# Work moved across the seams of the stages of a fused float32 network: experts begun inside the cross-attention's last row, gate by quarters, input norm of the convolution inside the top-k stage, the encoder's first queries ahead of its residuals

### Which function is being tuned?

```python
...
# block 2, cross-attention with 16 heads, ends in
out = jnp.einsum('bhij,bjhd->bihd', attn, v)
return out.reshape(B, NQ, IN_DIM) @ Wo.T + bo
...
# block 3, eight experts, two of them weighted per token
scores = xf @ W_gate + b_gate
topk_val, topk_idx = jax.lax.top_k(scores, TOP_K)
w = jnp.einsum('nk,nke->ne', topk_val, onehot)
h = jax.nn.relu(jnp.einsum('nd,edh->neh', xf, W1) + b1)
y = jnp.einsum('neh,ehd->ned', h, W2) + b2
out = jnp.einsum('ned,ne->nd', y, w)
...
# block 4, an encoder of four layers: attention, norm, feed-forward, norm
...
# block 5
scores = jnp.where(vision_mask[:, None, None, :], scores, -jnp.inf)
topv, topi = jax.lax.top_k(scores, K_TOP)          # 32 of 375, 4 heads
...
c_t = jnp.einsum('btg,bgd->btd', attn_mean, V)
x = layernorm(x_text, g_norm_in, b_norm_in)
scale_in, shift_in = jnp.split(c_t @ W_film_in + b_film_in, 2, axis=-1)
x = x * (1.0 + mod_gate * scale_in) + mod_gate * shift_in
y = s4d(x, log_dt, A_re, A_im, C_re, C_im, D_skip)  # a causal convolution
```

### What was edited?

- The shared bank of the cross-attention also serves the gate (one product for each quarter) and the turning of its weights; gate, top two and norm of the first three quarters are done between slots of the attention, with the statistics and the application of a norm apart.
- The expert steps begin when the last scores have been reduced; the last row's remaining steps (`tail`) are done one at a time between them. The experts' outputs of two rows share a bank, so each wait on that bank is for the pair.
- In the expert stage the norm of a quarter is applied after the next quarter's first expert.
- In the encoder the residuals are turned after the first query, key and value products, and the bias adds are spread over three steps.
- In block 5 the statistics of the input norm are taken at the start, GpSimd applies norm, gain and bias during the top-k stage into free memory, and the first four FiLM products are placed around the last row's context products.

```diff
         kg_high = sb("kg_high", [P, 2, KC, KHIGH, NS], pool=xat)
...
+        gate_m = sb("gate_m", [P, QB, 8], pool=moe)
+        gate_p = sb("gate_p", [P, QB, 8], pool=moe)
         gate_w = sb("gate_w", [P, B, E8], pool=moe)
-        gate_wt = sb("gate_wt", [E8, TOK], pool=moe)
+        gate_wt = q_s[0:E8, 1, :]
         moe_small = sb("moe_small", [P, KC * E8], pool=moe)
         moe_b2 = sb("moe_b2", [E8, D], pool=moe)
-        h_t = sb("h_t", [P, 2, KC, QT], pool=moe)
+        h_t = q_s[:, 0, :].rearrange("p (z k n) -> p z k n", z=2, k=KC)
         moe.close()
+        xat.close()
 
...
+        flat_f = XF[:, :, :].rearrange("p k n -> p (k n)")
+        xn_rows = [flat_f[0:T, 4 * D * q:4 * D * (q + 1)] for q in range(3)] + [
+            flat_f[0:T, 12 * D:14 * D], wc[0:T, 5362:5362 + 2 * D]]
+        xn_rows = [r.rearrange("t (i d) -> t i d", d=D) for r in xn_rows]
+        XN_AT = [(b // QB, b % QB) for b in range(12)] + [(3, 0), (3, 1), (4, 0), (4, 1)]
         m1 = XD
...
-                uses += [("xt", 2 * NQ - 2), ("xt", 2 * NQ - 1)]
+            if at == 6 and b > QB and b % QB == 2:
+                uses.append(("gate", b // QB - 1))
             return uses
 
-        SLOTS = range(-8, PAIRS + 8)
-        XAT_USES = [("q", i) for i in range(4)] + [u for n in SLOTS for u in slot_uses(n)]
+        def tail_use(i):
+
+            if i < NQ * E8 and i % E8 == 0:
+                return "gt", i // E8
+            return {1: ("rs", B - 1), 2: ("sum", B - 1), 3: ("wo", B - 1), 5: ("xt", 2 * NQ - 2),
+                    6: ("xt", 2 * NQ - 1), 7: ("gate", NQ - 1)}.get(i)
+
+        SLOTS = range(-8, PAIRS)
+        XAT_USES = ([("q", i) for i in range(4)] + [u for n in SLOTS for u in slot_uses(n)]
+                    + [tail_use(i) for i in range(NQ * E8) if tail_use(i)])
         XAT_AT = {u: i for i, u in enumerate(XAT_USES)}
         XAT_FREED = {"q": (q_copied, 0), "max": (max_added, 0), "rs": (rs_done, RS_0),
-                     "sum": (divided, 0), "wo": (wo_added, 0), "xt": (xf_ready, 8), "x1": (xf_ready, 6)}
...
+            def gate(q):
+                bank = xat_claim(pe, "gate", q)
+                pe.wait_ge(xf_ready, 8 + KC * (q + 1))
+                if q == 0:
+                    pe.wait_ge(gate_loaded, 32)
+                for i in range(QB):
+                    b = q * QB + i
+                    for k in range(KC):
+                        last = pe.matmul(bank[0:T, i * E8:(i + 1) * E8], XF[:, k, b * T:(b + 1) * T],
+                                         moe_small[:, k * E8:(k + 1) * E8], start=(k == 0), stop=(k == KC - 1))
+                last.then_inc(gate_ready, 1)
+
+            def turn_gate(q):
+                bank = xat_claim(pe, "gt", q)
+                pe.wait_ge(gate_done, q + 1)
+                for i in range(QB):
+                    last = pe.transpose(bank[0:E8, i * T:(i + 1) * T], gate_w[0:T, q * QB + i, :], ident[0:T, 0:T])
+                last.then_inc(gt_ready, 1)
+
             shared = {"q": queries, "max": turn_max, "sum": spread_sums, "rs": turn_sums, "wo": project,
-                      "xt": turn_residual, "x1": turn_input}
+                      "xt": turn_residual, "x1": turn_input, "gate": gate, "gt": turn_gate}
+
+            def tail(i):
+                if i == 0:
+                    weigh(PAIRS // 2 - 1)
+                if tail_use(i):
+                    kind, j = tail_use(i)
+                    shared[kind](j)
+
             for i in range(4):
                 queries(i)
             for n in SLOTS:
@@ -958,6 +1005,7 @@
                     shared[kind](i)
                 if n % 2 == 1 and 0 <= (n - 3) // 2 < PAIRS // 2:
                     weigh((n - 3) // 2)
+            return tail
...
+            def best_two(q):
+                dve.wait_ge(gate_ready, q + 1)
+                dve.tensor_tensor(gate_s[0:T, :, 0:E8],
+                                  xat_bank("gate", q)[0:T, 0:QB * E8].rearrange("p (b e) -> p b e", e=E8),
+                                  row("moe_bg", T).unsqueeze(1).to_broadcast([T, QB, E8]), ALU.add)\
+                    .then_inc(gate_added, 1)
+                dve.wait_ge(gate_added, q + 1)
+                for i in range(QB):
+                    last = dve.max(gate_m[0:T, i, :], gate_s[0:T, i, :])
+                link(last)
+                link(dve.tensor_copy(gate_p[0:T, :, 0:2], gate_m[0:T, :, 0:2]))
+
+            def weigh_two(q):
+                for i in range(QB):
+                    last = dve.match_replace(gate_r[0:T, i, :], gate_p[0:T, i, :], gate_s[0:T, i, :], -FILL)
+                link(last)
+                link(dve.tensor_tensor(gate_r[0:T, :, 0:E8], gate_r[0:T, :, 0:E8], gate_s[0:T, :, 0:E8],
+                                       ALU.not_equal))
+                dve.tensor_tensor(gate_w[0:T, q * QB:(q + 1) * QB, :], gate_r[0:T, :, 0:E8], gate_s[0:T, :, 0:E8],
+                                  ALU.mult).then_inc(gate_done, 1)
+
+            def rows_of(q):
+                return [XA[0:T, q * QB + i, :] for i in range(QB)]
+
+            def apply_rows(q, stats):
+                for i, x in enumerate(rows_of(q)):
+                    last = norm_apply(dve, stats, i, x, x)
+                last.then_inc(norm_done, 1)
 
             for n in SLOTS:
...
+                        add_row(i)
                         if i % QB == QB - 1:
                             dve.wait_ge(wo_added, i + 1)
-                            norm_rows(dve, link, i // QB)
+                            stats = norm_stats(dve, link, rows_of(i // QB))
+                    elif kind == "gate":
+                        best_two(i)
+                if n in (40, 72, 104):
+                    apply_rows((n - 40) // 32, stats)
+                if n in (55, 87, 119):
+                    weigh_two((n - 55) // 32)
+
+            held = []
+
+            def tail(i):
+                if i == 4:
+                    apply_rows(NQ - 1, held[0])
+                if tail_use(i):
+                    kind, j = tail_use(i)
+                    if kind == "rs":
+                        invert(j)
+                    elif kind == "sum":
+                        divide(j)
+                    elif kind == "wo":
+                        add_row(j)
+                        dve.wait_ge(wo_added, B)
+                        held.append(norm_stats(dve, link, rows_of(NQ - 1)))
+                    elif kind == "gate":
+                        best_two(j)
+                        weigh_two(j)
+
+            return tail
 
         def norm_rows(dve, link, q):
...
+        def y_bank(b):
+            return ps[4 + b // 2][0:T, (b % 2) * D:(b % 2 + 1) * D]
+
+        def moe_pe(pe, tail):
+            pe.wait_ge(max_done, PAIRS)
             pe.wait_ge(moe_loaded, 16)
 
             def hidden(i):
                 q, e = divmod(i, E8)
                 pair = moe_claim(pe, "h", i)
...
 
             def claim_y(j, i):
                 if j >= 1:
-                    pe.wait_ge(y_added, QB * (j - 1) + i + 1)
-                return ps[4 + i][0:T, 0:D]
+                    pe.wait_ge(y_added, QB * (j - 1) + (i | 1) + 1)
+                return y_bank(i)
 
             def outputs(i):
                 q, e = divmod(i, E8)
                 if e == 0:
+                    pe.wait_ge(gt_copied, q + 1)
                     for b in range(QB):
                         bank = claim_y(9 * q, b)
...
+            def apply_rows(q, stats):
+                for i in range(QB):
+                    x = XA[0:T, q * QB + i, :]
+                    last = norm_apply(dve, stats, i, x, x)
+                last.then_inc(norm_done, 1)
+
             for q in range(NQ):
                 for j in range(9):
+                    if j != 1:
+                        tail(E8 * q + max(j, 1))
                     for i in range(QB):
                         b = q * QB + i
                         n = QB * (9 * q + j) + i
                         x = XA[0:T, b, :]
-                        dve.wait_ge(y_out, n + 1)
+                        dve.wait_ge(y_out, n - i % 2 + 2)
                         if j:
+                            dve.wait_ge(gate_done, q + 1)
                             dve.wait_ge(y_added, n - QB + 1)
-                            last = dve.scalar_tensor_tensor(x, ps[4 + i][0:T, 0:D], gate_w[0:T, b, j - 1:j], x,
+                            last = dve.scalar_tensor_tensor(x, y_bank(i), gate_w[0:T, b, j - 1:j], x,
                                                             ALU.mult, ALU.add)
                         else:
-                            last = dve.tensor_tensor(x, ps[4 + i][0:T, 0:D], x, ALU.add)
+                            last = dve.tensor_tensor(x, y_bank(i), x, ALU.add)
                         last.then_inc(y_added, 1)
+                    if j == 1 and q >= 1:
+                        apply_rows(q - 1, stats)
                 dve.wait_ge(y_added, QB * 9 * (q + 1))
-                norm_rows(dve, link, q)
```

(189 more changed lines are left out.)

98 lines of the change are left out of this document (44 added, 54 removed).

### What did one profiled run look like?

How to read it: one execution, slowest core, us unless ns; L and a number is a source line. 1 busy time by engine, 2 the same in 40 slices (tenths; PEclk the granted TensorE clock), 3 DMA queues, 4 the chain that set the end, 5 groups by cost and what they waited for, 6 DMA issues and landing times.

```text
span 2528.4 us, 37624 instructions
## 1 busy us (share of the span) xinstructions
PE 2141.5 (85%) x15316; PEld 1493.9 (59%) x15316; DVE 1547.5 (61%) x3090; ACT 708.1 (28%) x1355; POOL 772.8 (31%) x707
## 2 busy tenths in 40 slices
PE   7888889999799978999999999887667775869886
PEld 2333457777566657878788787775445453336532
DVE  7998845555233325555656565575499896636546
ACT  6544333333112112222222222221222221211132
POOL 3334259876000034433444334332200001201101
PEclk8777789998699989999999999998767676879988
DMA  4212272221100010001001001000421111220001
GB/s 146 86 52 92 87 155 71 59 67 39 54 1 1 1 80 1 1 2 65 1 1 65 1 1 49 1 1 1 106 65 37 28 28 31 48 56 1 0 1 29
DMA packets 63597, 101.68 MB, mean 40 GB/s; under 512 B 32361, under 2 KB 56930, under 8 KB 62210
## 3 DMA queue, kind: packets, MB, share of 16 engines
q1 hardware_dynamic: 63426, 99.28, 13.8%
HBM read 78.77 MB, written 20.50 MB: 39 GB/s over the span
## 4 chain that ended last, share of the span: by engine, by line
PE 62%; DVE 22%; POOL 6%; ACT 3%; issue 3%; SPq 2%; DMA 2%; POOLq 0%; DVEq 0%; ACTq 0%
PE PS L1404 8%; PE PS L1420 8%; PE PS L1158 4%; DVE top L2158 4%; PE PS L1137 3%; DVE w_s L2167 3%; PE PS L1321 3%; PE PS L2043 2%; DVE ln_st L265 2%; PE PS L871 2%; PE PS L858 2%; PE PS L1349 2%; PE PS L1379 2%; PE PS L1431 2%; PE PS L404 2%
## 5 line engine op out<-in xcount | busy, mean ns | idle before, releaser
L284 POOL TENSOR_SCALAR ln_ve<-ln_mv 128x2 f32<-128x2 f32 (+1 forms) x91 | 20.9, 229 | 1309.4 <-DVE ln_mv L268 1309.3
L1596 DVE TENSOR_TENSOR p_x<-PS,cols 128x1024 f32<-128x1024 f32 x112 | 129.3, 1216 | 148.0 <-PE PS L1366 147.9
L1658 POOL TENSOR_TENSOR q_x<-q_f,cols 128x2048 f32<-128x2048 f32 x56 | 208.7, 3746 | 7.7 <-ACT q_f L1516 7.7
L1016 DVE TENSOR_REDUCE XD<-PS 112x2 f32<-112x750 f32 x128 | 120.1, 940 | 112.1 <-PE PS L858 111.9
L1224 DVE SCALAR_TENSOR_TENSOR XA<-PS,gate_w,XA 112x256 f32<-112x256 f32 x128 | 61.9, 484 | 133.7 <-PE PS L1158 133.7
L1928 PE MATMUL PS<-dg,e_p 112*125 112x112 f32 x384 | 82.5, 409 | 70.3 <-ACT dg L2111 70.3
L452 PE MATMUL PS<-bc_parts,ident 96*128 96x448 bf16 x256 | 106.0, 518 | 42.2 <-DVE st_h L686 28.9
L858 PE MATMUL PS<-enc_w,q_s 32*112 32x375 f32 x512 | 132.6, 544 | 4.7 <-DVE XD L1016 4.7
L984 ACT ACTIVATE e_t<-PS 125x672 f32<-125x672 f32 x128 | 93.5, 731 | 152.2 <-PE PS L871 152.2
L1486 ACT ACTIVATE wb<-PS,cols 128x256 f32<-128x256 f32 x224 | 90.8, 472 | 140.1 <-PE PS L1404 140.1
L1928 PEld LDWEIGHTS PS<-dg,e_p 112*125 112x125 f32 x384 | 79.3, 321 | 82.4 <-issue 82.4
(11 more groups left out here) (352 smaller groups left out, 4749.7 us busy)
## 6 DMA issues: line engine op xcount, KB each, us to landing
v_all_scratch<-v_st SPq DMA_DIRECT2D x16, 750.0 KB
v_t<-v_all_scratch SPq DMA_DIRECT2D x16, 750.0 KB
t_ring<-k_scratch SPq DMA_DIRECT2D x8, 784.0 KB, 11.9
enc_w<-in_enc_w SPq DMA_DIRECT2D x2, 3072.0 KB, 11.0
wc<-in_enc_w SPq DMA_DIRECT2D x2, 3072.0 KB, 11.5
k_all_scratch<-k_st SPq DMA_DIRECT2D x16, 375.0 KB
enc_w<-k_all_scratch SPq DMA_DIRECT2D x64, 93.8 KB, 3.6
ctx_k<-in_ctx SPq DMA_DIRECT2D x16, 281.2 KB
```

The source lines that it names most:

```text
L1016: dve.tensor_reduce(nm_w[0:T, g % 4, 64 * half + 16:64 * half + 49:32], PS[0:T, 2 * half:2 * half + 2, 0:S2], AX.X, ALU.max, negate=True). ...
L1596: last = dve.tensor_tensor(p_x[:, m, :, :, :], ps[1][:, m * P:(m + 1) * P].rearrange("p (h i) -> p h i", i=16).unsqueeze(2) .to_broadcast( ...
L1658: last = pool.tensor_tensor(q_x[:, c, :, :].rearrange("p t (h i) -> p t h i", i=16), q_f[:, k % 2, c, :].rearrange("p (t i) -> p t i", i=1 ...
```

### How long did it take before?

| what | value |
|---|---|
| median of 3 runs | 2531.08 us (2530.32 to 2533.37) |
| the profiled execution | 2530.24 us, span 2528.4 us |
| TensorE busy | 2141.5 us (85%), 62% of the chain that ended last |
| VectorE busy | 1547.5 us (61%), 22% of that chain |
| GpSimd busy | 772.8 us (31%), 6% of that chain |
| ScalarE busy | 708.1 us (28%), 3% of that chain |
| mean granted clock of TensorE | 0.883 of full speed |

### What happened to the run time?

New time over old: 0.9658, so faster.

The changed kernel takes 2449.02 us (median of 4 runs) beside 2532.22 us of the kernel before; the ratio is 0.9658, with an interval of 0.9621 to 0.9695. Three runs lie between 2440.16 and 2453.58 us; the fourth, of 2503.97 us at a mean granted clock of 0.852, is in the median and not in the ratio. The profiled execution is the one of 2453.58 us, span 2451.6 us.

A forecast was written before the change was run, and what follows sets the result against it. The prediction took the chain passing between engines at stage seams, while TensorE idles, as what could be shortened; 18 + 5 + 5 + 31 = 59 us off 2531 gave 2472 us, range 2454 to 2492 us.

The forecast's parts named there:

- the term for norms applied late: Three expert quarters and inside the attention: applying the norm late saves 5 us together.
- the durations of the moved products: Last top-k row: context 5.4, gather 2.9 and values 7.2 us; before the experts: gate 12.12, turning 3.15 us.
- Cross-attention to experts: Seam ahead of the first expert: expert steps between the tail's steps remove TensorE's idle time, 18 us; late norms, 5 us.
- The idle time ahead of the first expert: Before the first expert TensorE idles 5.23, 2.46 and 5.11 us, with smaller gaps some 18 us, all of which goes.
- The gate product (12.12 us) and the turning (3.15 us) stay on TensorE: Cross-attention to experts: both stay on TensorE wherever they are put, as TensorE bounds the attention too.
- Top-k to convolution: Last top-k row to convolution: norm ready, TensorE sets the time; convolution begins near 2168 instead of 2198.7, saving 31 us.
- a little: Top-k stage: GpSimd's new work may slow VectorE a little; no size given, held by the range.
- Encoder: Encoder start: seven bias adds, 8.75 us, leave the chain; query product and copy, some 3 us, show; saves 5 us.
- The strongest way to the other side: Expert steps: shared banks make TensorE wait for add pairs, 32 times 2 us or 64 us, ending near 2536 us.

### Why the direction was right and the size was not

The forecast was a gain of 59 us, to 2472 us; measured was a gain of 83 us, to 2449 us. The main cause of the faster time is that idle time of TensorE, at two seams and inside the attention, is gone or filled with work that was due anyway, and that products which had stood behind idle time ran at a higher clock: the part of the change from the cross-attention to the experts alone gave 41 us (2497.28 against 2539.03 us), the part in the top-k stage alone 36 us by its ratio of 0.9857, the encoder's part 7 us. The product of the three ratios is 0.967, beside 0.9658 for all. Two steps of the forecast failed: the term for norms applied late, and the durations of the moved products, which were taken over from stretches at half clock.

**Cross-attention to experts: forecast 23 us, measured 41 us.** This term was mis-sized. From the start of the attention to the last expert product the two profiles differ by 40.6 us: TensorE's idle time fell by 27.6 us and its busy time, for the same products, by 13.0 us (490.0 to 477.0). The forecast had only idle time in it, 23 us.

- The idle time ahead of the first expert, put at 18 us, was about right: in the 40.4 us between the attention's last score product and the first expert TensorE was busy for 24.05 us, so idle for 16.35 us, and none of it is left.
- "The norm applied late, -5 us together" is the first step that failed. I had looked at the norms of the expert quarters and had not read the attention itself, which I took to be bound by TensorE throughout. There VectorE stood 3.67 us waiting for GpSimd's root, which queued behind the convolution's preparation, and TensorE then stood 5.76 us waiting for VectorE; over the stage two such waits made 9.4 us and a third 3.5 us. With the norms alone put back to the old place, these waits returned (9.5 and 3.5 us), and the kernel took 18 us (9 to 27) more. In the profiles of those two kernels this stretch differs by 15.6 us, of which 9.0 us are idle time of TensorE and 6.6 us are products that took longer.
- "The gate product (12.12 us) and the turning (3.15 us) stay on TensorE" was right as work and wrong as time; this is the second step that failed. Both durations had been read at a granted clock of 0.50 to 0.53. Placed among other products, four quarters of the gate take about 6.6 us, and the turning 2.2 us. When idle time in the old kernel was filled with idle products and nothing else was changed, the gate product fell from 12.12 to 8.85 us and the turning from 3.1 to 1.7 us. The forecast had nothing for shorter durations; the profiles show the 13.0 us above, for the attention and the way to the last expert product together, and no run took this part away by itself.

**Top-k to convolution: forecast 31 us, measured 36 us (27 to 46) by the run with this part alone.** The path was right: TensorE's FiLM and flip products set the pace, and the convolution kept its length (35.8 us before, 36.0 after). In the trace the seam is shorter by 39.3 us. The 8 us beyond the forecast are the last row's three products, taken over at 15.5 us and run in 2.84 + 1.38 + 3.59 = 7.8 us. They had run at a granted clock of 0.50, and ran at 1.00.

Is that the change or luck? Partly each. In the three kernels that gave TensorE work right ahead (the changed one, the one with this part alone, and the old one with its idle time filled) the context product took 2.6 to 2.8 us. In the five with 9.6 to 11.6 us of idle time ahead it took 5.0 to 5.4 us each time. Of those five, two nevertheless ran gather and values at full clock (1.61 and 3.83 us) and three did not (2.90 and 7.20 us). So the clock of the first product after idle time follows from what stands before it; that of the following ones differs between kernels whose work there is the same.

**The top-k stage gave back 8 us**, which the forecast had only as "a little". About 4 us is contention: VectorE's masking operation, which keeps the weights of the scores that were found, took 36.7 us in sum in all three kernels with GpSimd's norm work in this stage, and 32.3 or 32.4 us in the five others. Both rows are from the changed kernel's timeline:

```profile
1791.13 0.54 DVE L2321 SCALAR_TENSOR_TENSOR e_p<-w_s,e_p 112x375 f32<-112x375 f32 x1
1791.14 2.73 POOL L2418 TENSOR_TENSOR XF<-XF,enc_w 112x1024 f32<-112x1024 f32 x1
1791.60 2.68 DVE L2321 SCALAR_TENSOR_TENSOR e_p<-w_s,e_p 112x375 f32<-112x375 f32 x1
```

VectorE's operation with two inputs, started at 1791.60, ended at 1794.28, just after GpSimd's had ended at 1793.87; its twin had taken 0.54 us. The maximum and the replacement, which read one large input, kept their 0.54 and 0.53 us. The Trainium skill, "SBUF — State Buffer", section "SBUF: two separate sides", has it that GpSimd and a VectorE operation with two inputs from there share a pair of ports under an exclusive lock, held for a whole instruction; this trace agrees. The rest comes mostly from one more wait of VectorE, of 5.2 us, behind a values product that ran at half clock (7.20 instead of 3.83 us); VectorE's waits there rose from 9.5 to 12.8 us in all. From the first row's reciprocal to the last's, the changed kernel took 295.5 us. Five kernels in which VectorE and GpSimd had the old work in this stage took 287.5, 288.2, 288.6, 293.3 and 293.6 us, so that wait comes and goes without the change.

**Encoder: forecast 5 us, measured 6.9 us (3.3 to 10.1).** Right within what can be told. The bias adds left the chain, the query product and its turning showed, and the first score product ran at full clock.

**The strongest way to the other side did not occur.** Two rows in one bank might have made TensorE wait in each expert step. A step takes 3.01 + 3.45 us before and after, and the adds fit beneath the hidden product.

The range was too narrow on the side of a larger gain: it allowed for no wait inside the attention and for no product that gets shorter by being moved, and both errors have the same sign.

### What carries over to other kernels?

Before taking over the duration of a product that is to be moved, look at the granted clock of its stretch: work read behind idle time costs up to twice what it costs among other products. Read the whole stage that a wait is taken out of, and not only its end; a stage in which an engine looks full on average can hold a few waits of 3 to 6 us, and a norm whose root comes from another engine is worth splitting, with other work between statistics and application (18 us here). Filling idle time with useless products is no substitute for moving work: it sped up the products behind it and gave 5 us, where moving work gave 41 and 36 us.

### What did the runs show of the hardware?

- Behind 9.6 to 11.6 us of idle time TensorE's context product ran at half clock almost throughout (5.0 to 5.4 us) in all five kernels that had such idle time, and the next ones at either clock. The Trainium skill, "TensorE: Matmul & The Clock Gate", section "What's actually happening", describes a gate between 1.2 and 2.4 GHz that goes by how busy TensorE has been; that fits the first product, and the two outcomes for the following ones were told apart by no run here.
- TensorE can be granted a low clock while busy: in the last 27 us of the attention the changed kernel was busy for 25.77 us and was granted 0.55, and the kernel before, in its last 31 us there, 0.78. What lowers it there stayed open.
- Idle time filled with products that nobody reads raised the clock of the products right behind it: with nothing else changed, the gate product took 8.85 instead of 12.12 us, and the last row's three products 8.1 instead of 15.5 us. Over the runs the kernel's mean granted clock rose only from about 0.876 to about 0.884.
